# Paired score products on 64-row halves in the self attention of a four-layer megakernel

## The diff under test

The keys of a group are kept twice, `KS[s][0]` with zeros in the rows of heads 1 and 3, `KS[s][1]` with zeros in those of heads 0 and 2; two new columns of the mask tensor carry these zeros and the row of -1. Each score product now takes 64 rows, those of two heads: heads 0 and 1 lie in the lower half, heads 2 and 3 in the upper, and the zeros leave one head of each. A pair is one head from each half, into two neighbouring banks. `third` works in such pairs too, and one exponential covers two banks. Banks 0 to 6 are one ring: three pairs for `second` and `third`, bank 6 for single products. The buffers for exponentials are seven pairs where there were nineteen singles. In `order`, the pieces of `first`, `third` and `fourth` get other places: `third` begins at 0.4 of a step and ends in the next one.

```diff
@@ -243,14 +243,14 @@
         slot = [PT[:, 512 * i:512 * i + 512] for i in range(10)]
 
 
         QN = [[STG[:, 0:512], STG[:, 512:1024]], [QB[:, 3072:3584], QB[:, 3584:4096]]]
         KNv = [[KN[:, 0:512], KN[:, 512:1024]], [KB[:, 3072:3584], KB[:, 3584:4096]]]
         QS = [QB[:, 512 * n:512 * n + 512] for n in range(3)]
-        KS = [KB[:, 512 * n:512 * n + 512] for n in range(3)]
+        KS = [[KB[:, 1024 * n + 512 * m:1024 * n + 512 * m + 512] for m in range(2)] for n in range(3)]
         MXs = [KB[:, 4096 + 16 * n:4112 + 16 * n] for n in range(2)]
         MTs = [KB[:, 4608 + 128 * n:4736 + 128 * n] for n in range(2)]
-        exps = slot[0:8] + [MT[:, :], mkb[:, 0:1024].bitcast(F32), mkb[:, 1024:2048].bitcast(F32), S1[:, 512:1024], OC[:, 512:1024]]
-        exps += [CX[:, c:c + 512] for c in (1536, 2048, 2560, 4096 + 1536, 4096 + 4864, 4096 + 5376)]
+        exps = [PT[:, 1024 * n:1024 * n + 1024] for n in range(4)] + [mkb[:, :].bitcast(F32), CX[:, 1536:2560], CX[:, 8960:9984]]
         SELm = RR[:, 6144:8192].rearrange("p (k g n) -> p k g n", k=4, g=4)
 
         KM = [CX[:, 4096 + 1232 * n:4096 + 1232 * n + 1232].rearrange("p (b r k) -> p b r k", b=4, r=4) for n in range(2)]
@@ -347,7 +347,7 @@
 
             vd, scale, ready = 8, r8, "l3s"
             wq, wk, wv, wo = w4[:, 0:128], w4[:, 128:256], w4[:, 256:384], one(w4[:, 384:512])
-            bq, bk, minus = cols[:, 17:18], cols[:, 18:19], cols[:, 19:20]
+            bq, bk = cols[:, 17:18], cols[:, 18:19]
 
         a4 = Self()
         units = [(kind, b) for kind in ("l0x", "l0f", "l1x", "l2x", "l2f", "l3x") for b in range(NB)]
@@ -444,11 +444,15 @@
         def qs_free(s):
 
             if s >= 3:
-                return scored.at("s", s - 3, 3, 3)
+                return scored.at("s", s - 3, 3, 1)
             return finT.at(23, 3) if s >= 2 else scored.at(22, 3, 3)
 
         def ks_free(s):
-            return scored.at("s", s - 3, 3, 3) if s >= 3 else scored.at(23, 3, 3)
+            return scored.at("s", s - 3, 3, 1) if s >= 3 else scored.at(23, 3, 3)
+        def half(j):
+            return slice(64 * (j // 2), 64 * (j // 2) + 64)
 
 
         before = {2: 0, 3: 1, 8: 2, 9: 3, 10: 8, 11: 9, 20: 10, 21: 11, 22: 20, 23: 21}
@@ -968,8 +972,8 @@
                         k, frees = banks.take_pair(rmax, "s", s, t, p2)
                         for free in frees:
                             w.wait_ge(*free)
-                        for j in (2 * p2, 2 * p2 + 1):
-                            m = mm(e, PS[:, k + j % 2, :], Q[32 * j:32 * j + 32, 128 * t:128 * t + 128], K[32 * j:32 * j + 32, :])
+                        for j in (p2, p2 + 2):
+                            m = mm(e, PS[:, k + j // 2, :], Q[half(j), 128 * t:128 * t + 128], K[p2][half(j), :])
                         m.then_inc(*raw("s", s, t, p2))
                         yield
 
@@ -984,10 +988,13 @@
                 Q, K = QS[s % 3], KS[s % 3]
                 w.wait_ge(*mq[s % 2].at("s", s))
                 for c in range(4):
-                    for j in range(4):
-                        k = 4 + (4 * c + j) % 3
-                        w.wait_ge(*banks.take_at(k, expd, "s", s, c, j))
-                        mm(e, PS[:, k, :], K[32 * j:32 * j + 32, 128 * c:128 * c + 128], Q[32 * j:32 * j + 32, :]).then_inc(*scored("s", s, c, j))
+                    for p2 in range(2):
+                        k, frees = banks.take_pair(expd, "s", s, c, p2)
+                        for free in frees:
+                            w.wait_ge(*free)
+                        for j in (p2, p2 + 2):
+                            m = mm(e, PS[:, k + j // 2, :], K[p2][half(j), 128 * c:128 * c + 128], Q[half(j), :])
+                        m.then_inc(*scored("s", s, c, p2))
                         yield
 
             def fourth(s):
@@ -996,12 +1003,13 @@
                 w.wait_ge(*banks.take_at(7, ots, "s", b, g))
                 w.wait_ge(*vprep.at("s", b))
                 for c in range(4):
-                    w.wait_ge(*expd.at("s", s, c, 3))
+                    w.wait_ge(*expd.at("s", s, c, 1))
                     for j in range(4):
-                        m = mm(e, PS[32 * j:32 * j + 32, 7, :], vv[:, c, 4 * g + j, :], exps[eslots.of(weighed, "s", s, c, j)], c == 0, c == 3)
+                        E = exps[eslots.of(weighed, "s", s, c, j % 2)]
+                        m = mm(e, PS[32 * j:32 * j + 32, 7, :], vv[:, c, 4 * g + j, :], E[:, 512 * (j // 2):512 * (j // 2) + 512], c == 0, c == 3)
                     m.then_inc(*weighed("s", s, c))
-                    for j in range(4):
-                        weighed.also("s", s, c, j)
+                    for p2 in range(2):
+                        weighed.also("s", s, c, p2)
                     yield
                 yield
 
@@ -1134,7 +1142,7 @@
                 if name == "banks":
                     banks.only(places)
                 elif name == "self":
-                    banks.only(range(4), True)
+                    banks.only(range(7), True)
                 elif name == "experts3":
                     banks.only(range(8))
 
@@ -1409,7 +1417,10 @@
                 yield
                 w.wait_ge(*kproj.at("s", s))
                 w.wait_ge(*ks_free(s))
-                e.activation(KS[s % 3], PS[:, banks.of(kact, "s", s), :], ACT.Identity, bias=a4.minus, scale=1.0).then_inc(*kact("s", s))
+                for n in range(2):
+                    m = e.activation(KS[s % 3][n], PS[:, banks.of(kact, "s", s), :], ACT.Identity, bias=msk[:, 44 + n:45 + n],
+                                     scale=msk[:, 42 + n:43 + n])
+                m.then_inc(*kact("s", s))
                 yield
 
             def second(s):
@@ -1423,11 +1434,13 @@
 
             def third(s):
                 for c in range(4):
-                    for j in range(4):
-                        p, free = eslots.take(weighed, "s", s, c, j)
+                    for p2 in range(2):
+                        p, free = eslots.take(weighed, "s", s, c, p2)
                         w.wait_ge(*free)
-                        w.wait_ge(*scored.at("s", s, c, j))
-                        e.activation(exps[p], PS[:, banks.of(expd, "s", s, c, j), :], ACT.Exp, bias=0.0, scale=a4.scale).then_inc(*expd("s", s, c, j))
+                        w.wait_ge(*scored.at("s", s, c, p2))
+                        k = banks.of(expd, "s", s, c, p2)
+                        e.activation(exps[p].rearrange("p (a n) -> p a n", a=2), PS[:, k:k + 2, :], ACT.Exp, bias=0.0,
+                                     scale=a4.scale).then_inc(*expd("s", s, c, p2))
                         yield
 
             def fourth(s):
@@ -2018,7 +2031,7 @@
                     for p2 in range(2):
                         k = banks.of(rmax, "s", s, t, p2)
                         w.wait_ge(*raw.at("s", s, t, p2))
-                        o = MXs[s % 2].rearrange("p (j t) -> p t j", t=4)[:, t, 2 * p2:2 * p2 + 2]
+                        o = MXs[s % 2].rearrange("p (h l t) -> p t l h", h=2, l=2)[:, t, p2, :]
                         e.tensor_reduce(o, PS[:, k:k + 2, :], AX, ALU.max).then_inc(*rmax("s", s, t, p2))
                         yield
 
@@ -2026,7 +2039,7 @@
                 yield
 
             def third(s):
-                yield from idle(16)
+                yield from idle(8)
 
             def fourth(s):
                 yield from idle(5)
@@ -2645,18 +2658,22 @@
                 hook({21: "l3x1"}.get(i, ""))
             weave((back(23), [0.06, 0.31, 0.38, 0.56, 0.63, 0.81, 0.88]), (tail(22), [0.05 * n for n in range(9)]), (self_norms(0), 20))
             hook("self")
+            scores, values = {}, {}
             for i in range(19):
                 b, g = i // 4, i % 4
                 streams = []
                 if i < 16:
-                    streams.append((first(i), [0.03, 0.09]))
+                    streams.append((first(i), [0.45, 0.5]))
                 if 1 <= i <= 16:
                     streams.append((second(i - 1), [0.01 + 0.122 * n for n in range(8)]))
                 if 2 <= i <= 17:
                     streams.append((maxima(i - 2), [0.07]))
-                    streams.append((third(i - 2), [0.25 + 0.046 * n for n in range(16)]))
+                    scores[i], values[i] = third(i - 2), fourth(i - 2)
+                    streams.append((islice(scores[i], 5), [0.4 + 0.125 * n for n in range(5)]))
+                    streams.append((islice(values[i], 2), [0.68, 0.93]))
                 if i >= 3:
-                    streams.append((fourth(i - 3), [0.0, 0.06, 0.12, 0.18, 0.5]))
+                    streams.append((scores[i - 1], [0.025 + 0.125 * n for n in range(4)]))
+                    streams.append((values[i - 1], [0.18, 0.43, 0.52]))
                 if i == 0:
                     streams.append((tail(23), 36))
                 if i >= 7 and g == 3:
@@ -2726,6 +2743,10 @@
         msk[:, 32 + n], msk[:, 38 + n] = part // 8 == n, -1.0 * (part == n)
     for n in range(2):
```

(3 more changed lines are left out.)

## The computation

```python
hn = _layernorm(x, ln1_g, ln1_b)
q = (hn @ wq + bq).reshape(b, s, NH, D).transpose(0, 2, 1, 3)     # k and v likewise, NH = 16, D = 8
scores = jnp.einsum('bhqd,bhkd->bhqk', q, k) / jnp.sqrt(jnp.float32(D))
attn = jax.nn.softmax(scores, axis=-1)
o = jnp.einsum('bhqk,bhkd->bhqd', attn, v)
...
x = x + (o @ wo + bo)
```

## The kernel as it stood

| | before |
|---|---|
| time, median of 3 runs | 1265.5 us (1261.96 to 1270.53) |
| profiled execution, own time | 1264.58 us |
| its span | 1262.8 us |
| granted TensorE clock, mean | 0.787 |
| busy: TensorE, VectorE, ScalarE, GpSimd | 1003.5, 607.1, 430.6, 203.1 us |
| chain of work that ended last | TensorE 61%, VectorE 19%, issue 6%, ScalarE 6%, GpSimd 4%, DMA 3% |

### One profiled run, no edit

How to read it: one execution, slowest core, us unless ns; L and a number is a source line. 1 busy time by engine, 2 the same in 40 slices (tenths; PEclk the granted TensorE clock), 3 DMA queues, 4 the chain that set the end, 5 groups by cost and what they waited for, 6 DMA issues and landing times.

```text
span 1262.8 us, 14399 instructions
## 1 busy us (share of the span) xinstructions
PE 1003.5 (79%) x5226; PEld 530.7 (42%) x5226; DVE 607.1 (48%) x1598; ACT 430.6 (34%) x863; POOL 203.1 (16%) x200
## 2 busy tenths in 40 slices
PE   4777859987677755939988887799888999988892
PEld 2343446644233434726742333323342343335661
DVE  5345645345445442355334344746665565633431
ACT  2333414433213311113223223346454445453341
POOL 1100052251511111062101000100100000200222
PEclk7789779989668757967788888567867667768987
DMA  8300011221350001120010000000000000000212
GB/s 289 141 1 1 1 59 59 80 70 54 106 176 7 7 20 36 47 54 2 6 34 1 1 1 1 0 1 1 1 1 1 1 1 5 13 18 15 65 49 65
DMA packets 46286, 47.10 MB, mean 37 GB/s; under 512 B 5542, under 2 KB 36286, under 8 KB 45833
## 3 DMA queue, kind: packets, MB, share of 16 engines
q1 hardware_dynamic: 42120, 38.19, 9.7%
q0 software_dynamic: 4096, 7.99, 2.1%
HBM read 28.58 MB, written 17.83 MB: 37 GB/s over the span
## 4 chain that ended last, share of the span: by engine, by line
PE 61%; DVE 19%; issue 6%; ACT 6%; POOL 4%; DMA 3%; SPq 1%; POOLq 0%; DVEq 0%; ACTq 0%
PE PS L179 53%; DVE KB L1623 3%; DVE KB L2022 3%; PE PS L635 3%; DVE Ht L1527 1%; POOL OT L2231 1%; ACT CX L1430 1%; PE PS L1102 1%; DMA QB<-KB 1%; DVE OT L1666 1%; SPq L2357 1%; DVE st L1514 1%; POOL d L2305 1%; ACT PT L1270 1%; DVE X L1875 1%
## 5 line engine op out<-in xcount | busy, mean ns | idle before, releaser
L2022 DVE TENSOR_REDUCE KB<-PS 128x2 fp32r<-128x1024 f32 x128 | 154.4, 1223 | 109.2 <-PE PS L179 108.9
L1270 ACT ACTIVATE PT<-PS 77x512 f32<-77x512 f32 x192 | 98.0, 590 | 173.7 <-PE PS L179 173.7
L179 PE MATMUL PS<-CX 32*77 32x512 f32 (+2 forms) x896 | 131.6, 606 | 18.8 <-DVE OT L1666 7.5
L179 PE MATMUL PS<-QB,KB 32*128 32x512 f32 x256 | 118.2, 632 | 16.6 <-DMA QB<-KB 10.0
L2214 POOL TENSOR_TENSOR ve<-ve,nh 128x4 f32<-128x4 f32 x40 | 41.2, 1029 | 532.3 <-DVE ve L1522 532.3
L1623 DVE TENSOR_REDUCE KB<-PS 128x16 fp32r<-128x1232 f32 x48 | 69.1, 1440 | 70.5 <-PE PS L179 70.5
L179 PE MATMUL PS<-KB,QB 32*128 32x512 f32 x256 | 82.6, 622 | 15.6 <-DVE KB L2022 4.5
L179 PE MATMUL PS<-RA,RB 128*128 x152 | 85.3, 646 | 10.3 <-issue 4.0
L179 PEld LDWEIGHTS PS<-QB,KB 32*128 32x128 f32 x256 | 51.4, 235 | 75.3 <-ACT PT L1430 20.5
L179 PEld LDWEIGHTS PS<-CX 32*128 32x128 f32 (+1 forms) x896 | 49.4, 202 | 66.6 <-issue 22.2
L1430 ACT ACTIVATE PT<-PS 128x512 f32<-128x512 f32 x112 | 60.0, 613 | 28.2 <-PE PS L179 27.9
(11 more groups left out here) (295 smaller groups left out, 1689.2 us busy)
## 6 DMA issues: line engine op xcount, KB each, us to landing
RB<-d SPq DMA_DIRECT2D x16, 256.0 KB, 2.9
o<-CX SPq DMA_DIRECT2D x10, 256.0 KB, 2.4
RA<-in_l_w SPq DMA_DIRECT2D x1, 2304.0 KB, 11.6
d<-OT SPq DMA_DIRECT2D x2, 1024.0 KB, 6.5
RB<-in_l_w SPq DMA_DIRECT2D x1, 2048.0 KB, 8.9
RA<-in_l_w SPq DMA_DIRECT2D x1, 2048.0 KB, 15.6
d<-OT SPq DMA_DIRECT2D x2, 960.0 KB, 11.1
o<-PT SPq DMA_DIRECT2D x6, 256.0 KB, 2.3
```

The source lines that it names most:

```text
L179: return e.matmul(o, l, r, start=first, stop=last, skip_group_check=True)
L1270: e.activation(slot[s][0:NK, :], PS[0:NK, 4 + j, :], ACT.Exp, bias=0.0, scale=a.scale).then_inc(*expd(i, r, j))
L2022: e.tensor_reduce(o, PS[:, k:k + 2, :], AX, ALU.max).then_inc(*rmax("s", s, t, p2))
```

## Forecast, written ahead of the run

TensorE's in-order stream, with its waits for consumers of PSUM, was taken to bound the self attention. Pairing (2.2 us) and DMA wait (0.85 us) over 16 groups save about 50 of 1265.5 us: 1215 us, between 1150 and 1262.

## Timing with the edit

The edit cost 1.4% of the run time.

| | before | after |
|---|---|---|
| time, median of 10 runs each | 1264.27 us (1254.74 to 1270.53) | 1282.13 us (1272.94 to 1286.20) |
| ratio after / before | | 1.0135, 95% interval 1.0101 to 1.0170 |
| profiled execution, own time; span | 1264.58; 1262.8 us | 1277.27; 1275.5 us |
| granted TensorE clock, mean over the span | 0.787 | 0.818 |

What follows compares the result with a forecast made beforehand.

Steps and rivals of the forecast that it cites:

- a sum of 3 us a group: Self attention: pairing and shorter DMA waits together save 3.05 us a group, times 16 groups, about 50 us of 1265.5.
- pairing takes 2.2 us a group from TensorE: Second scores in self attention: 7.3 us a group singly, against 5.1 for paired first scores, so pairing gives about 2.2.
- most of the wait for the maxima's DMA goes: Second scores' row: 0.85 us a group of idle, mostly this wait; starting at 0.4 of a step removes most.
- the even spread could give more: Even places in the step could gain beyond the sum, since VectorE needs only some 12.5 us a group; no size given.
- the clock was the large unknown: TensorE's clock, 0.65 to 0.67 in self attention: steadier work could hold the fast level longer, or run slow throughout.
- ScalarE gains little and VectorE's reductions stay: Eight double-width exponentials replace sixteen of 0.61 us; second key copy adds some 0.6 us; eight reductions of 1.22 us stay.
- The way to the other side that was named: Single products queue on bank 6, scores share three pairs: 1.2 us a group lost, nothing gained, 1285 us; slower had chance 0.12.

## Review

### Why the prediction was wrong

The forecast was 1215 us, by a sum of 3 us a group; the time rose from 1264.27 to 1282.13 us.

The main cause is the new places in the step, not the pairs. With the new places alone, on the kernel before with its single exponentials and its one key copy, the kernel took 1317.9 us against 1262.1 (ratio 1.0427); with the pairs alone, at the old places (and with an eighth pair of buffers for exponentials, which these places need), 1257.6 against 1263.4 (0.9963). The two do not simply add: the places cost 4.3% with single products and 1.7% with paired ones (1.0135 / 0.9963), and the pairs gain 0.4% at the old places and 2.8% at the new ones (1.0135 / 1.0427). Most of what the places cost was a lower clock of TensorE: with the places alone the self attention took 52.7 us longer, and 38.8 us of that was busy time at a mean clock of 0.58 instead of 0.69.

Of the places, two were moved by themselves, and that of the products of the values is the dearer. They are set close behind the scores whose exponentials they need: ScalarE has two key copies and an eviction ahead of one of these exponentials, and TensorE, in order, stands still for up to 2.1 us, 19.3 us in 12 waits. With the value products one eighth of a step later, and the eviction of an output with them, the changed kernel took 1231.9 us, 50 us less; with the value products left and the evictions of queries and keys moved behind the exponentials instead, 1258.6 us, 24 us less. Both edits took the long waits away, so the order on ScalarE is shown as their cause. But TensorE's idle time stayed almost as long (75.8 us in the changed kernel, 71.9 and 74.3 us in these two), and the gain came as busy time at a higher clock: 289.4 us at 0.75, against 250.0 at 0.88 and 271.7 at 0.80.

Point by point:

- That pairing takes 2.2 us a group from TensorE: wrong, and the step that carried the sum. With the pairs alone the kernel was 5.8 us faster, some 0.4 us a group. The forecast subtracted the busy times of two rows of products, 88.2 us for single ones and 61.4 for paired ones. Those single products ran side by side with others on TensorE, and their rate was ScalarE's: in the timeline of before three took 1.47 us, each weight load (PEld) released by an exponential (L1430), while a pair of first scores ran beside them:

```profile
956.47 1.47 PE L179 MATMUL PS<-QB,KB 32*128 32x512 f32 x3 [0.28 <-ACT CX L1430]
...
957.45 0.18 PEld L179 LDWEIGHTS PS<-QB,KB 32*128 32x128 f32 x1 [0.31 <-ACT PT L1430]
...
957.45 0.73 PE L179 MATMUL PS<-KB,QB 32*128 32x512 f32 x2
```

  Afterwards the paired ones took 51.1 us as hoped, yet TensorE's work had not shrunk: its busy time in the self attention times its mean clock is 312.1 x 0.69 = 215 us before and 289.4 x 0.75 = 217 us after, and between 204 and 223 us in all eight kernels that were traced. What varies more is the clock and the idle time: with the pairs alone busy time fell by 40.4 us at a clock of 0.82, and idle time, on which the forecast put no price, rose by 28.1 us. The page "Perfetto Trace Analysis" of the Trainium skill (Identifying the Most-Contended Engine) says that matmul busy share is no good measure of how near TensorE is to its limit. The traces agree: the changed kernel and the one with later value products hold the same products and show busy shares of 79% and 78%, in 365.2 and 321.9 us.
- That most of the wait for the maxima's DMA goes: right by itself, and no gain. In the part that the forecast read (860 to 1120 us of the span) this wait of the second scores fell from 6.0 to 1.2 us, over the whole self attention from 10.0 to 7.1 us. But the idle time before the second scores rose in that part from 10.3 to 17.0 us, 15.1 of it waits for the reductions.
- That the even spread could give more, with nothing put down for its price: wrong, the step that turned the sign. The places alone cost 4.3%. An even place in the list says how far apart things are issued, not whether the engine that they wait for has other work first. The order of ScalarE between a score and its value product was not read.
- That the clock was the large unknown: right. It rose from 0.69 to 0.75 in the self attention, and TensorE's busy time fell by 22.7 us, which the 34.9 us of added idle time overran.
- That ScalarE gains little and VectorE's reductions stay: near enough. The exponentials took 1.03 us for two instead of 0.61 for one, the second key copy took 0.77 us where some 0.6 was forecast, ScalarE's busy time in the self attention went from 173.9 to 181.5 us, and the reductions stayed at 1.22 us.
- The way to the other side that was named, 1285 us by bank 6 and the shared pairs: its time came out, and it is not the main cause, since with bank 6 and the shared pairs kept but the old places the kernel took 1257.6 us. With the new places the banks may still cost something. The waits that it named are there, 3.9 us of single products behind the query's eviction and 18.6 us for the reductions. With a pair of banks for the second scores alone the kernel took 1274.8 us and with single products in any bank 1272.4, so that 7 and 10 us came back, and in both other waits grew in their place.

What stays open: why the clock is 0.88 with the value products later and 0.80 with the copies later, at idle times of 71.9 and 74.3 us. The later value products traded 16 us of waits for exponentials for 17 us of waits for reductions, so nearly all that they gained came as busy time at a higher clock. That the removal of the waits of 2 us raised it fits, but no run isolates it; nor does one show why the new places lowered it with single products. The second key copy was not taken away by itself, nor were the two edits of the banks made in one kernel.

### What to carry to other kernels

Where every engine walks an order fixed in advance, place a consumer by what its producer's engine still has ahead of it, not by an even grid: write down, for the piece that TensorE will stop at, all that ScalarE does before it. Test a change of two parts as two kernels, and both ways round, since here places that cost 4.3% alone and pairs that gain 0.4% alone gave a loss of 1.35% together, and value products shifted by an eighth of a step decided between 1282 and 1232 us. And do not add up busy times of rows of products: compare TensorE's busy time times its clock, and its idle time, over the whole stage.

### What the runs showed of the hardware

- The granted clock decided more than the waits. Of the stretches of the self attention, that of the kernel before ran at 0.69, that with the new places and single products at 0.58, and those with pairs on 64 rows at 0.75 to 0.88. The least idle ones were not the fastest: TensorE was busy for 88% of the stretch (312.13 of 353.06) at 0.69, for 86% (350.91 of 405.74) at 0.58, and for 78% (249.96 of 321.90) at 0.88. The clock records of these stretches hold two levels alone, half and full, 1.2 and 2.4 GHz; the means lie between them by the share of time spent at each. The page "TensorE: Matmul & The Clock Gate" of the Trainium skill (What's actually happening) says the same, that the gate is binary; the trace agrees, and the same pair of products lasts 0.79 us at one and 0.50 us at the other.
- An activation over two neighbouring banks of PSUM, 1024 elements a partition, took 1.03 us where one of 512 took 0.61. In a row without waits, two single ones took 1.08 us in the trace of before, so the width saved almost nothing there.
- The key copy took 0.77 us each with its scale read from a column of SBUF, and 0.69 us before, with a constant scale of 1; no run changes the scale alone.
